# The first inputs in two packed transfers, biases in two fp32r parts, the first scores behind the gates

## What was changed

The seven loads that the start needs (two of x, constants, attention weights, row weights, row bias, biases) become three: x of the first group in one transfer, `early` (identity, attention weights, row weights) and `late` (row biases, ranks, gates, biases). The transfers from w1 on are issued only once x has landed. The biases are kept in two fp32r parts instead of three bf16 ones, which makes the route, the gate and the bias parts fp32r tiles of 128 rows, the upper 64 of them zero. Dummy products go from twelve to eight in front, and one each behind the setup products and before the second transposes. On the matrix engine the route's spreading comes before the first low-part products, and group 0's score products directly behind its first four gates. On GpSimd the first keys are split before the weights, the second piece of w2 only after the next group's xn; on VectorE the statistics of group 1 are parted around the first `hid_lo`.

```diff
-WARM = 12
+WARM = 8
...
-Q = 3
+Q = 2
 QE = Q * E
...
+W1_ENDS = (OPEN, OPEN + 1, NB)
 W2_ENDS = (2, 4, NB)
...
-            sp.dma_start(x[:, first(0)], x_d[:, first(0)]).then_inc(x0_in, 16)
-            sp.dma_start(x[:, first(1)], x_d[:, first(1)]).then_inc(x1_in, 16)
-            sp.dma_start(const[:, 0:C_MASK], const_d[:, 0:C_MASK]).then_inc(const_in, 16)
-            sp.dma_start(wattn[:], wattn_d).then_inc(wattn_in, 16)
+            sp.dma_start(x[:, 0:GT], x_d[:, 0:GT]).then_inc(x0_in, 16)
+            sp.dma_start(early[:], early_d).then_inc(early_in, 16)
+
+            sp.wait_ge(x0_in, 16)
             sp.dma_start(w1[:], w1_d).then_inc(w1_in, 16)
+            sp.dma_start(late[:], late_d).then_inc(late_in, 16)
             sp.dma_start(w2[:], w2_d).then_inc(w2_in, 16)
-            sp.dma_start(const[:, C_MASK:], const_d[:, C_MASK:]).then_inc(mask_in, 16)
+            sp.dma_start(mask[:], mask_d).then_inc(mask_in, 16)
             sp.dma_start(x[:, GT:], x_d[:, GT:]).then_inc(xrest_in, 16)
             sp.dma_start(x_byT[:], xT_d).then_inc(xT_in, 16)
...
-            pool.dma_start(row_b[:, 0:D + E], bvr_d.partition_broadcast(P)).then_inc(bvr_in, 16)
+            pool.wait_ge(half_set, 1)
+            pool.memset(route[QE:, :].bitcast(F32), 0.0).then_inc(route_zero, 1)
...
+            def split_w1(piece):
+                w = piece_of(W1_ENDS, piece)
+                wait(pool, w1_hi_ready, min(piece, 1) + 1)
+                pool.tensor_tensor(w1_lo[:, w], w1[:, w], w1_hi[:, w].bitcast(F32),
+                                   ALU.subtract).then_inc(w1_lo_ready, 1)
...
-            pool.wait_ge(half_set, 1)
+            pool.wait_ge(route_zero, 1)
             norm_scale_first(0)
             norm_scale_first(1)
-            pool.wait_ge(w1_hi_ready, 1)
-            pool.tensor_tensor(w1_lo[:, 0:W1_FIRST], w1[:, 0:W1_FIRST], w1_hi[:, 0:W1_FIRST].bitcast(F32),
-                               ALU.subtract).then_inc(w1_lo_ready, 1)
+            split_w1(0)
 
             pool.wait_ge(gate_ready, 2)
+            split_keys(0)
             split_w2(0)
-            pool.wait_ge(w1_hi_ready, 2)
-            pool.tensor_tensor(w1_lo[:, W1_FIRST:], w1[:, W1_FIRST:], w1_hi[:, W1_FIRST:].bitcast(F32),
-                               ALU.subtract).then_inc(w1_lo_ready, 1)
+            split_w1(1)
+            split_w1(2)
+            norm_scale(1)
+
+            pool.wait_ge(xn_ready, 2 * NT)
             split_w2(1)
-            split_keys(0)
-            for g in range(NG):
+            split_values(0)
+            split_w2(2)
+            split_scores(0)
+            split_values(1)
+            for g in range(1, NG):
                 if g < last:
                     norm_scale(g + 1)
-                if g == 0:
-
-                    pool.wait_ge(xn_ready, 2 * NT)
-                    split_values(0)
-                    split_w2(2)
-                else:
-                    split_keys(g)
+                split_keys(g)
                 split_scores(g)
...
-            act.dma_start(bias[:], b_d).then_inc(bias_in, 16)
-            act.dma_start(row_w[:, 0:D + E], wvr_d).then_inc(wvr_in, 16)
-            act.wait_ge(bias_in, 16)
-            act.activation(bias_parts[:], bias[:], ACT.Copy).then_inc(parts_ready, 1)
+            act.wait_ge(setup_mm, 1)
+            act.activation(row_w[:, D + E:VW], ps_att[:, S_W:S_U], ACT.Copy).then_inc(roww_ready, 1)
+            act.activation(u_col[:], ps_att[:, S_U:S_U + 1], ACT.Copy).then_inc(u_ready, 1)
+            act.activation(g_hi[:], ps_att[:, 0:D], ACT.Copy).then_inc(g_hi_ready, 1)
+
             act.wait_ge(xT_mm, 1)
             act.activation(xT[:, 0:HT, :], xk_first[0], ACT.Copy).then_inc(xT_ready, 1)
-            act.wait_ge(setup_mm, 1)
-            act.activation(row_w[:, D + E:VW], ps_att[:, S_W:S_U], ACT.Copy).then_inc(roww_ready, 1)
-            act.wait_ge(rest_ready, 1)
-            act.activation(bias_parts[0:2 * E, :], bias_rest[0:2 * E, :], ACT.Copy).then_inc(parts_ready, 1)
-            act.activation(u_col[:], ps_att[:, S_U:S_U + 1], ACT.Copy).then_inc(u_ready, 1)
-            act.activation(g_hi[:], ps_att[:, 0:D], ACT.Copy).then_inc(g_hi_ready, 1)
+            act.activation(xT_hi[:, first(0)], xk_first[0], ACT.Copy).then_inc(xT_hi_ready, 1)
             act.wait_ge(setup_mm, 2)
+            act.wait_ge(late_in, 16)
             act.activation(row_b[:, D + E:VW], ps_hid[LEAD - 1][:, 0:1], ACT.Copy).then_inc(rowb_ready, 1)
-
             act.wait_ge(w1_in, 16)
-            act.activation(w1_hi[:, 0:W1_FIRST], w1[:, 0:W1_FIRST], ACT.Copy).then_inc(w1_hi_ready, 1)
-            act.activation(xT_hi[:, first(0)], xk_first[0], ACT.Copy).then_inc(xT_hi_ready, 1)
+            w1_early, w1_rest = slice(0, W1_ENDS[0] * P), slice(W1_ENDS[0] * P, E * H)
+            act.activation(w1_hi[:, w1_early], w1[:, w1_early], ACT.Copy).then_inc(w1_hi_ready, 1)
             act.wait_ge(xT_late_ready, 1)
             act.activation(xT_hi[:, first(1)], xk_first[1], ACT.Copy).then_inc(xT_hi_ready, 1)
-            act.activation(w1_hi[:, W1_FIRST:], w1[:, W1_FIRST:], ACT.Copy).then_inc(w1_hi_ready, 1)
-            act.wait_ge(rest2_ready, 1)
-            act.activation(bias_parts[0:E, :], bias_rest2[0:E, :], ACT.Copy).then_inc(parts_ready, 1)
+            act.activation(bias_parts[:], bias, ACT.Copy).then_inc(bias_hi_ready, 1)
+            act.activation(w1_hi[:, w1_rest], w1[:, w1_rest], ACT.Copy).then_inc(w1_hi_ready, 1)
             act.wait_ge(w2_in, 16)
-            act.activation(w2_hi[:, w2_piece(0)], w2[:, w2_piece(0)], ACT.Copy).then_inc(w2_hi_ready, 1)
+            w2_early, w2_rest = slice(0, W2_ENDS[0] * D), slice(W2_ENDS[0] * D, NB * D)
+            act.activation(w2_hi[:, w2_early], w2[:, w2_early], ACT.Copy).then_inc(w2_hi_ready, 1)
             act.wait_ge(u_ready, 1)
             evacuate_keys(0)
-            w2_late = slice(W2_ENDS[0] * D, NB * D)
-            act.activation(w2_hi[:, w2_late], w2[:, w2_late], ACT.Copy).then_inc(w2_hi_ready, 1)
             evacuate_route(0)
+            act.activation(w2_hi[:, w2_rest], w2[:, w2_rest], ACT.Copy).then_inc(w2_hi_ready, 1)
...
             def build_gate(b0, b1):
 
                 rows = slice(b0 * EB, b1 * EB)
-                shape = [QE, (b1 - b0) * EB, H]
-                dve.tensor_tensor(gate[:, rows, :], bias_parts[:, D:].unsqueeze(1).broadcast_to(shape),
-                                  const[0:QE, C_GATE + b0 * EB:C_GATE + b1 * EB].unsqueeze(2).broadcast_to(shape),
+                shape = [P, (b1 - b0) * EB, H]
+                dve.tensor_tensor(gate[:, rows, :],
+                                  bias_parts[:, D:].bitcast(F32).unsqueeze(1).broadcast_to(shape),
+                                  late[:, L_GATE + b0 * EB:L_GATE + b1 * EB].unsqueeze(2).broadcast_to(shape),
                                   ALU.min).then_inc(gate_ready, 1)
...
+            def split_x_first(h):
+                wait(dve, xT_hi_ready, h + 1)
+                dve.tensor_tensor(xT_lo[:, first(h)], xk_first[h], xT_hi[:, first(h)].bitcast(F32),
+                                  ALU.subtract).then_inc(xT_lo_ready, 1)
+
             dve.wait_ge(x0_in, 16)
             norm_stats_first(0)
-            dve.wait_ge(x1_in, 16)
             norm_stats_first(1)
             norm_apply(0, range(0, HT))
-            dve.wait_ge(parts_ready, 1)
-            dve.tensor_tensor(bias_rest[:], bias[:], bias_parts[:], ALU.subtract).then_inc(rest_ready, 1)
+            dve.wait_ge(early_in, 16)
+            dve.tensor_tensor(bqk[:], early[:, A_BQ:A_BK], early[:, A_BK:A_K], ALU.mult).then_inc(bqk_ready, 1)
             norm_apply(0, range(HT, NT))
-            dve.wait_ge(wattn_in, 16)
-            dve.tensor_tensor(bqk[:], wattn[:, A_BQ:A_BK], wattn[:, A_BK:A_K], ALU.mult).then_inc(bqk_ready, 1)
-            dve.wait_ge(const_in, 16)
-            dve.tensor_copy(ident_bf[:], const[:, C_ID:C_DESC]).then_inc(ident_ready, 1)
+            dve.tensor_copy(ident_bf[:], early[:, A_ID:A_Q]).then_inc(ident_ready, 1)
+            dve.wait_ge(g_hi_ready, 1)
+            dve.tensor_tensor(g_lo[:], ps_att[:, 0:D], g_hi[:].bitcast(F32), ALU.subtract).then_inc(g_lo_ready, 1)
             dve.wait_ge(xT_mm, 2)
             dve.tensor_copy(xT[:, HT:, :], xk_first[1]).then_inc(xT_late_ready, 1)
-            dve.wait_ge(g_hi_ready, 1)
-            dve.tensor_tensor(g_lo[:], ps_att[:, 0:D], g_hi[:].bitcast(F32), ALU.subtract).then_inc(g_lo_ready, 1)
-            dve.wait_ge(parts_ready, 2)
-            dve.tensor_tensor(bias_rest2[0:E, :], bias_rest[0:E, :], bias_parts[0:E, :],
-                              ALU.subtract).then_inc(rest2_ready, 1)
-            for h in range(2):
-                dve.wait_ge(xT_hi_ready, h + 1)
-                dve.tensor_tensor(xT_lo[:, first(h)], xk_first[h], xT_hi[:, first(h)].bitcast(F32),
-                                  ALU.subtract).then_inc(xT_lo_ready, 1)
-            dve.wait_ge(bvr_in, 16)
+            split_x_first(0)
```

(150 more changed lines are left out.)

2 lines of the change are left out of this document (1 added, 1 removed).

## The program it belongs to

```python
xn = (x - mean) / sqrt(var + 1e-5)
q, k, v = split(xn @ W_qkv.T + b_qkv, 3)
M = where(i >= j, 0.99 ** (i - j), 0)
att = ((q @ k.T) / sqrt(128) * M) @ v
e = argmax(xn @ router_w.T + router_b)      # one of 32 experts per token
h = relu(xn @ weights1[e] + bias1[e])       # 128 -> 32
y = relu(h @ weights2[e] + bias2[e])        # 32 -> 128
out = x + att + y
```

## Baseline

| | |
|---|---|
| time, median of 3 | 86.92 us (86.89 to 87.11) |
| the profiled execution's own time | 86.94 us |
| its span in the trace | 85.2 us |
| PE busy | 80.1 us (94%) |
| DVE busy | 57.7 us (68%) |
| ACT busy | 36.2 us (43%) |
| POOL busy | 21.7 us (26%) |
| chain that ended last | PE 84%, DMA 6%, DVE 2% |

### Its profile

The page is one execution under the profiler, slowest core; times in us unless marked ns, Lnnn a source line. Parts: engine busy times, 40 slices in busy tenths (PEclk is TensorE's granted clock), DMA queues, the critical chain, the costliest instruction groups (busy, mean ns, idle before and its releaser), DMA issues.

```text
span 85.2 us, 1356 instructions
## 1 busy us (share of the span) xinstructions
PE 80.1 (94%) x439; PEld 63.2 (74%) x439; DVE 57.7 (68%) x187; ACT 36.2 (43%) x74; POOL 21.7 (26%) x29
## 2 busy tenths in 40 slices
PE   5998899899999999999999999999999999999950
PEld 5997774487778776787979676778787778888940
DVE  0485896989999956664899775963994663663630
ACT  6204967821902266415622447219122674164000
POOL 5060606934740043300500073000500303023000
PEclk9999999999999999999999999999999999999999
DMA  1989990000000002000000003000000020000003
GB/s 27 192 282 415 424 383 31 0 0 4 0 8 0 0 0 93 30 0 8 4 0 0 0 0 123 0 0 0 0 4 8 0 114 9 0 0 0 0 0 123
DMA packets 2326, 4.86 MB, mean 57 GB/s; under 512 B 272, under 2 KB 1408, under 8 KB 2192
## 3 DMA queue, kind: packets, MB, share of 16 engines
q1 hardware_dynamic: 2016, 4.56, 14.3%
q10 hardware_dynamic: 256, 0.14, 0.8%
q0 software_dynamic: 48, 0.08, 0.6%
HBM read 3.73 MB, written 1.05 MB: 56 GB/s over the span
## 4 chain that ended last, share of the span: by engine, by line
PE 84%; DMA 6%; DVE 2%; SPq 1%; issue 1%; ACT 1%; DVEq 0%
PE ps_hid L654 8%; PE ps_hid L631 8%; PE ps_hid L633 8%; PE ps_hid L632 8%; PE ps_y L667 6%; PE ps_y L668 6%; PE ps_y L670 6%; DMA wattn<-in_wattn 6%; PE ps_a L719 3%; PE ps_b L719 3%; PE ps_b L760 2%; PE ps_att L773 2%; PE ps_xk L703 2%; DVE hid_lo L429 2%; PE ps_y L693 1%
## 5 line engine op out<-in xcount | busy, mean ns | idle before, releaser
L429 DVE SCALAR_TENSOR_TENSOR hid_lo<-ps_hid,hid_hi 128x512 fp32r<-128x512 f32 x31 | 21.2, 688 | 15.3 <-ACT hid_hi L337 14.7
L337 ACT ACTIVATE hid_hi<-ps_hid 128x512 fp32r<-128x512 f32 x31 | 18.3, 599 | 21.3 <-PE ps_hid L654 21.3
L667 PE MATMUL ps_y<-hid_hi,w_hi 128*128 128x512 f32 x24 | 12.5, 519 | 0.0
L631 PE MATMUL ps_hid<-xT_hi,w_hi 128*128 128x512 f32 x28 | 11.6, 413 | 0.3 <-DVE hid_lo L429 0.3
L654 PE MATMUL ps_hid<-route,gate 96*128 96x512 bf16 x31 | 11.2, 389 | 0.1
L633 PE MATMUL ps_hid<-xT_hi,w_lo 128*128 128x512 f32 x28 | 11.0, 394 | 0.0
L632 PE MATMUL ps_hid<-xT_lo,w_hi 128*128 128x512 f32 x28 | 11.0, 393 | 0.0
L294 POOL TENSOR_TENSOR sc_lo<-sc,sc_hi 128x512 fp32r<-128x512 f32 x4 | 5.2, 1288 | 18.1 <-ACT sc_hi L366 18.1
L670 PE MATMUL ps_y<-hid_lo,w_hi 128*128 128x512 f32 x24 | 9.6, 401 | 0.0
L668 PE MATMUL ps_y<-hid_hi,w_lo 128*128 128x512 f32 x24 | 9.5, 397 | 0.0
L654 PEld LDWEIGHTS ps_hid<-route,gate 96*128 96x128 bf16 x31 | 2.7, 97 | 7.5 <-issue 6.8
(11 more groups left out here) (161 smaller groups left out, 165.6 us busy)
## 6 DMA issues: line engine op xcount, KB each, us to landing
w<-in_w SPq DMA_DIRECT2D x2, 512.0 KB, 6.3
x_byT<-in_xT SPq DMA_DIRECT2D x1, 1024.0 KB, 9.8
x<-in_x SPq DMA_DIRECT2D x1, 768.0 KB, 7.9
outT_d<-outT SPq DMA_DIRECT2D x3, 256.0 KB, 2.4
x<-in_x SPq DMA_DIRECT2D x2, 128.0 KB, 2.8
outT_d<-outT SPq DMA_DIRECT2D x2, 128.0 KB, 2.0
wattn<-in_wattn SPq DMA_DIRECT2D x1, 129.0 KB, 5.1
const<-in_const SPq DMA_DIRECT2D x1, 128.0 KB, 6.5
```

The source lines that it names most:

```text
L337: act.activation(hid_hi[:, b, :], hid_bank(k), ACT.Relu).then_inc(hid_hi_ready, 1)
L429: dve.scalar_tensor_tensor(hid_lo[:, b, :], hid_bank(k), 0.0, hid_hi[:, b, :].bitcast(F32), ALU.max, ALU.subtract).then_inc(hid_lo_ready, 1)
L631: pe.matmul(acc, w1_hi[:, w], cols(xT_hi, g), start=True, stop=False)
L667: pe.matmul(ps_y[:], w2_hi[:, w], hid_hi[:, b, :], start=False, stop=False)
```

## Timing with the edit

Run time went down by 0.6%.

| | before | after |
|---|---|---|
| time, median of 5 | 87.05 us (86.89 to 87.28) | 86.44 us (86.32 to 86.66) |
| ratio, 95% interval | | 0.994 (0.9916 to 0.9965) |
| the profiled execution's own time | 86.94 us | 86.66 us |
| its span | 85.2 us | 84.9 us |
| PE busy | 80.1 us | 79.3 us |

The kernel got 0.6 us faster (0.3 to 0.7 us by the interval), where 1.4 us was forecast. The profiled execution of after is the slowest of its five, so the two spans differ by only 0.3 us.

What follows compares the result with a forecast made beforehand. From about 17 us the matrix engine runs without a break, so only that stream's start and remaining work reach the end. Sum: 1.1 + 0.9 - 0.6 = 1.4 us, 86.92 to 85.5 us, range 84.8 to 86.4.

Steps and rivals of the forecast that it cites:

- an earlier start: Start of the kernel: fewer first transfers bring the first hidden products near 8.7 instead of 9.77 us, a gain of 1.1 us.
- scores moved into a wait: Group 0's first scores, 1.15 us, go where the matrix engine mostly waits for two hid_lo: worth up to 0.9 us.
- a late piece of w2_lo: GpSimd: second piece waits for the next xn; with group 1's statistics ahead of the first hid_lo, 0.6 us given back.
- the two-part biases: Bias products on the matrix engine: fp32r parts replace bf16 at the same matmul pace, so no change in time.
- half-pace rival: Warm-up: shorter first run and gaps keep the matrix engine at half pace about 3 us; near 87.5 us, slower given 0.07.

## Afterwards

### Why the prediction was only half right

The direction was right and the size was not: 1.4 us was forecast and 0.6 us was measured, in a range that ended at 86.4 us, where 86.44 us came out. The prediction added 1.1 us for an earlier start and 0.9 us for scores moved into a wait, took off 0.6 us for a late piece of w2_lo, and put the two-part biases at nothing. The main cause of the missing time is behind that nothing: with the biases in two parts the one-hot that spreads the route (the product that lays each token's expert out over rows, for the gates) became 64 columns wide, and around a 64-column weight load among 128-column ones the matrix engine ran empty. The stretch of the four spreading products and the y product behind them grew from 0.51 to 0.77 us in each of three groups, 0.78 us in all. With the one-hot put back to 96 columns and nothing else changed, the kernel took 85.83 us, 0.6 us less than the changed one (0.5 us by the ratios to the kernel before), and that lies in the forecast range. The kernel before with only 64 columns there, and a zero fill that this needed, got 0.6 to 1.3 us slower.

The second step that failed is the start, by 0.5 to 0.8 us. That is read from traces; no run isolates it, and x put back into two transfers brought no time (86.43 us). The smaller give-back, 0.6 us forecast and next to nothing measured, covered a good part of the two.

Point by point, by the chain of waits of the two traces:

- **The start, said to gain 1.1 us, gained 0.28 us.** The prediction let x, in one transfer of 256 KB, land near 3.5 us, so that the normalised x would be done where it was before, near 6.9 us, and the first hidden products would start near 8.7 us. x landed at 4.40 us, its normalised form was done at 7.69 us, and the first hidden products started at 9.49 instead of 9.77 us. (In two other profiles with the same loads, x landed at 4.20 and 4.22 us and they started at 9.18 and 9.13 us, a gain of about 0.6 us.) What the prediction had wrong is the claim that one transfer in place of two changes nothing for x. Before, the first half was in by 3.14 us and the second by 4.47 us, and VectorE did the first half's statistics in between. In one transfer the whole comes at 4.40 us, hardly sooner than the second half did, and the second half's statistics start at 5.30 instead of 4.47 us, behind the first's; that is the 0.80 us. The estimate of 3.5 us had no row behind it. Two transfers alone would not have mended it: with them and the rest as changed, the first half of x was in at 3.13 us again, but the packed weights released the matrix engine only at 5.79 instead of 5.09 us, and the time stayed at 86.43 us. The stretches of the changed kernel:

```profile
2.00:3.20 1.20, 1.20 (x7) 1.20 (x7) 0.00 (x0) 0.21 (x2) 0.82 (x1) 1.00 0.75 157
3.20:4.40 1.20, 1.20 (x8) 1.16 (x6) 0.00 (x0) 0.00 (x0) 0.00 (x0) 1.00 0.75 265
4.40:5.10 0.70, 0.16 (x3) 0.01 (x1) 0.65 (x4) 0.00 (x0) 0.00 (x0) 1.00 0.06 22
```

  (window, its length, busy time of the matrix engine, its weight loads, VectorE, ScalarE and GpSimd; the last three columns are the granted clock, the share of the DMA engines and GB/s). From 2.0 to 4.4 us they moved 1.2 x 157 + 1.2 x 265 = 506 KB, nearly all of x and the packed weights together. Taken by themselves, x's bytes would have been through by about 3.5 us at these rates (an estimate: 188 KB by 3.20 us, the rest 0.3 us later), but the packed weights, issued 0.43 us behind, were moved in the same stretch, and the trace doesn't tell which bytes went first. The larger rows did not make the first microsecond faster (157 GB/s, against 203 in the same stretch before). A little time also passes between the last bytes and the landing: in finer windows the rate was 66 GB/s from 4.40 to 4.60 us, 11 until 4.80 us and nothing after, and the packed weights landed at 5.09 us.
- **The first scores behind the gates, said to be worth up to 0.9 us, came out about right.** From the first hidden products to the transposes of group 1, with the same work between, the lead grew from 0.28 to 1.07 us, 0.79 us with all that was moved there. What the experiment measures is the move with its give-back, forecast at 0.9 less 0.6, 0.3 us: with the scores alone put back the kernel took 86.92 us, as the kernel before, so it is worth 0.5 us (0.6 by the ratios), and without it the rest of the change comes out even.
- **The 0.6 us given back at the second piece of w2_lo were 0.29 us, and 0.27 us came back soon after.** The piece, the low part of the second products' weights for blocks 2 and 3, ended at 19.71 us, near the 19.53 us (18.80 plus 0.73) that was forecast; but as the start was 0.8 us later than forecast, the matrix engine wanted it only near 19.8 us. So this term came out small in part because the start had been missed. The product could not follow the one before it closely and took 0.48 us instead of 0.23, behind 0.04 us of waiting. Behind that, group 1's row products took 1.10 us in the chain where they had taken 1.34 us, which the prediction had not looked at.
- **"The bias parts in fp32r take the place of bf16 at the same matmul pace, so nothing there"** is the step behind the main cause. The pace of the gates was the same, 0.23 us each, as said. What was passed over is that the same edit changes the shape of another product, the spreading of the route.
- **The half-pace rival (too short a warm-up leaves the engine at half pace, 87.5 us) did not come in the changed kernel.** The setup products behind the eight dummies ran at 0.11 us a pass in the profile of the changed kernel. In a profile of the kernel with 96 columns, with the same eight dummies, a pass still took 0.22 us at 5.5 us, and its first hidden products started sooner all the same, at 9.18 us. The danger was real. With x in two transfers and eight dummies the matrix engine was idle for 1.02 us before the packed weights in the profiled execution, its passes took 0.21 us until about 9 us, and that execution took 87.68 us where the three others took 86.2 to 86.5. And with the wait for x ahead of w1 taken out, the first weights came 1.1 us later, the granted clock in the profiled execution fell to 0.50, and the kernel took 88.81 us, though executions of it with the clock at 1.00 took 88.8 us as well.

The sum of the chain: 0.28 + 0.79 - 0.29 + 0.27 - 0.78 = 0.27 us, close to the 0.3 us between the two spans. The medians differ by 0.6 us, as the profiled execution of the changed kernel was its slowest. How much an earlier x would bring stays open: with x in two transfers and ten dummies the first hidden products came 0.36 us earlier in the trace, and the time, 86.43 us, did not move; but there the dummies, until 5.62 us, held the start.

### What to carry to other kernels

When an edit changes how many copies or parts a value has, look for every product whose weights change their width: here four products of 0.22 us together cost 0.26 us more by going from 96 to 64 columns between 128-column ones. Padding them back cost 0.14 us per group on VectorE (0.56 instead of 0.42 us for the one-hot), off the critical path in groups 1 to 3 but on it in group 0. Before two loads are made one, look whether work starts on the first while the second is under way: here the first half of x had been in 1.3 us before the second, and the statistics done meanwhile now come later. Of what was forecast, work moved into a wait came out nearest. Count a load as there when its semaphore says so, 0.3 to 0.5 us after its last bytes for the packed weights, and keep what isn't needed yet from being issued behind what is.

### What was not expected of the hardware

- Four products with 64 columns of bf16 weights took longer, with the product that follows them, than four with 96: 0.77 against 0.51 us, in the changed kernel and in the one before alike.
- The transfer of x landed at 4.40 us when the issue of w1 waited for it and at 5.30 us when w1 was issued 0.5 us behind the packed weights, and five more transfers behind it, though x was issued first on the same queue.
- The dummy products ran at half pace (0.22 us a pass, 0.11 in the setup products behind them) while the granted clock of the records says 1.00, so that column alone doesn't tell when the engine is up to speed; the length of a pass does.
